# Row sums of a streamed matrix: 30 pieces added by accumulating DMAs, and split instead of multiplied in fp32

### What does this kernel compute?

```python
# x: 4096 x 128, adj: 4096 x 4096, fp32
def layer0(x, A):                       # a = alpha[0]
    A1 = a * A;  A1[i, i] += 1 - a
    deg = A1.sum(axis=1)                # the row sums of adj are needed here
    inv = where(deg == 0, 0, 1 / deg)
    return relu((inv[:, None] * A1 @ x) @ W.T + b)
def layer1(x, L):                       # Chebyshev terms, K = 5
    t = [x, L @ x]
    for _ in range(2, 5): t.append(2 * (L @ t[-1]) - t[-2])
    return einsum('kni,kio,k->no', stack(t), theta, coeff)
x = layernorm(x + layer0(x, adj))
x = layernorm(x + layer1(x, adj))
```

### Which lines change?

In each step from the third on (`DMA_FROM = 2`) the first pieces that are used once, up to six (`DMA_SUMS`), are marked `queued`: 6, 6, 6, 6, 4 and 2 in steps 2 to 7, 30 in all. A queued piece is no longer direct but split, and VectorE no longer adds it. GpSimd reads it a second time from HBM, by a DMA into a new buffer `queue_sum`: the first of a step overwrites it, the others accumulate, and each is issued once the one before has landed. At the end of the step GpSimd makes three additions instead of one. `half_sum` has one buffer instead of two, the raw slots go from eight to seven, and the DMA scratch doubles.

```diff
-RAW_SLOTS = 8
+RAW_SLOTS = 7
+DMA_FROM, DMA_SUMS = 2, 6
...
+        once = pc["s"] == 0 and not pc["twice"]
+        queued = steps[pc["g"]].setdefault("queued", [])
+        pc["queued"] = once and pc["n"] >= DMA_FROM and len(queued) < DMA_SUMS
+        if pc["queued"]:
+            queued.append(pc)
+        pc["direct"] = once and not pc["queued"]
...
-        half_sum = sb("half_sum", [P, 2, BLK])
+        queue_sum = sb("queue_sum", [P, PW])
+        half_sum = sb("half_sum", [P, BLK])
...
-                    if old["s"] == 0:
+                    if old["s"] == 0 and not old["queued"]:
                         sp.wait_ge(summed, in_sum[i - RAW_SLOTS])
...
+            queued = 0
             for st in steps[:NB]:
                 g = st["g"]
-                pool.wait_ge(summed, in_sum[st["last"]])
-                if g >= 2:
-                    pool.wait_ge(deg_done, g - 1)
-                nc.gpsimd.tensor_tensor(half_sum[:, g % 2, :], col_sum[:, g % 2, 0:BLK], col_sum[:, g % 2, BLK:PW],
-                                        ALU.add).then_inc(halved, 1)
+                mine = [q for q in queue_sums if q[0] == g]
+                for k, (_, n, m, part_of) in enumerate(mine):
+                    if queued:
+                        pool.wait_ge(queue_added, 16 * queued)
+                    if k == 0:
+                        if g >= 1:
+                            pool.wait_ge(halved, g)
+                        pool.dma_start(queue_sum[:], a_pieces[n, m, part_of]).then_inc(queue_added, 16)
+                    else:
+                        pool.dma_start(queue_sum[:], a_pieces[n, m, part_of], accum_op=ALU.add).then_inc(queue_added, 16)
+                    queued += 1
+                half = half_sum[:]
+                if g >= 1:
+                    pool.wait_ge(deg_done, g)
+                if mine:
+                    pool.wait_ge(queue_added, 16 * queued)
+                    link(nc.gpsimd.tensor_tensor(half, queue_sum[:, 0:BLK], queue_sum[:, BLK:PW], ALU.add))
+                    pool.wait_ge(summed, in_sum[sum_last[g]])
+                    link(nc.gpsimd.tensor_tensor(half, half, col_sum[:, g % 2, 0:BLK], ALU.add))
+                    nc.gpsimd.tensor_tensor(half, half, col_sum[:, g % 2, BLK:PW], ALU.add).then_inc(halved, 1)
+                else:
+                    pool.wait_ge(summed, in_sum[sum_last[g]])
+                    nc.gpsimd.tensor_tensor(half, col_sum[:, g % 2, 0:BLK], col_sum[:, g % 2, BLK:PW],
+                                            ALU.add).then_inc(halved, 1)
...
-                if pc["s"] == 0:
+                if pc["s"] == 0 and not pc["queued"]:
                     k = pc["g"]
...
-    nc = bacc.Bacc("TRN2", target_bir_lowering=False, num_devices=1, dynamic_dma_scratch_size=1024)
+    nc = bacc.Bacc("TRN2", target_bir_lowering=False, num_devices=1, dynamic_dma_scratch_size=2048)
```

More of the change, by code:

```diff
@@ L56, in plan_pieces @@
                 blocks += [(g, n, m, twice) for m in before]
-    pieces = [dict(s=steps[g]["s"], g=g, n=n, m=m, part=q, twice=twice, direct=steps[g]["s"] == 0 and not twice)
-              for g, n, m, twice in blocks for q in range(PPB)]
+    pieces = [dict(s=steps[g]["s"], g=g, n=n, m=m, part=q, twice=twice) for g, n, m, twice in blocks for q in range(PPB)]
     count = {True: 0, False: 0}
     for pc in pieces:
+        once = pc["s"] == 0 and not pc["twice"]
[4 more added lines that the diff above has]
+        pc["direct"] = once and not pc["queued"]
         pc["at"] = count[pc["direct"]]
@@ L143, in graph_layers @@
     split = [h for h, pc in enumerate(pieces) if not pc["direct"]]
-    in_sum = {}
+    in_sum, sum_first, sum_last = {}, {}, {}
+    adds = 0
     for h, pc in enumerate(pieces):
-        if pc["s"] == 0:
-            first = h == steps[pc["g"]]["first"]
-            in_sum[h] = h - pc["g"] + (1 if first else 0)
+        if pc["s"] == 0 and not pc["queued"]:
+            g = pc["g"]
+            adds += g in sum_first
+            in_sum[h] = adds + (g not in sum_first)
+            sum_first.setdefault(g, []).append(h)
+            sum_last[g] = h
+    queue_sums = [(pc["g"], pc["n"], pc["m"], pc["part"]) for pc in pieces if pc["queued"]]
     FINAL = (SWEEPS - 1) * NB
@@ L202, in graph_layers @@
         summed, halved, pool_chain = sem("summed"), sem("halved"), sem("pool_chain")
+        queue_added = sem("queue_added")
         dve_chain = sem("dve_chain")
@@ L378, in split_lo @@
                 dve.wait_ge(raw_in[i % RAW_SLOTS], raw_due(i))
-                if pc["s"] == 0:
+                if pc["s"] == 0 and not pc["queued"]:
                     k = pc["g"]
-                    acc, first = col_sum[:, k % 2, :], steps[k]["first"]
-                    if i == first + 1:
+                    acc, first = col_sum[:, k % 2, :], sum_first[k][0]
+                    if i == sum_first[k][1]:
                         if k >= 2:
@@ L613, in degrees @@
                 for t in range(MT):
-                    ins = nc.tensor.matmul(p_deg[:, t:t + 1], half_sum[:, g % 2, t4(t)], ones[:], start=True, stop=True)
+                    ins = nc.tensor.matmul(p_deg[:, t:t + 1], half_sum[:, t4(t)], ones[:], start=True, stop=True)
                 ins.then_inc(deg_done, 1)
```

### Where does the old version spend its time?

One profiled execution on the slowest core, in us unless ns is written; L12 is line 12 of the kernel. 1 busy time (PEld: TensorE's weight loads), 2 busy tenths in 40 slices (PEclk: granted clock), 3 DMA queues, 4 the chain that ended last, 5 costly groups with the idle time before them and its releaser, 6 DMA issues.

```text
span 999.1 us, 12452 instructions
## 1 busy us (share of the span) xinstructions
PE 978.8 (98%) x4144; PEld 749.8 (75%) x4144; DVE 692.6 (69%) x859; ACT 416.6 (42%) x482; POOL 17.5 (2%) x15
## 2 busy tenths in 40 slices
PE   8999999999997999999999999999999999999997
PEld 3455666777786788888878888887788888888885
DVE  5999988999895665555476555455765455488984
ACT  2132323334344344444344444434444444458763
POOL 0000000000000000000000000000000000000000
PEclk9999999999998999999999999999999999999999
DMA  9987776746574566666666666555666666579991
GB/s 346 389 282 237 240 250 208 261 164 234 209 241 143 189 205 201 205 204 199 201 207 215 209 199 203 193 208 176 230 208 195 221 197 207 192 231 332 360 385 58
DMA packets 67069, 225.68 MB, mean 226 GB/s; under 512 B 7232, under 2 KB 11584, under 8 KB 67008
## 3 DMA queue, kind: packets, MB, share of 16 engines
q1 hardware_dynamic: 62784, 222.79, 65.0%
q10 hardware_dynamic: 4224, 2.10, 0.7%
HBM read 222.76 MB, written 2.10 MB: 225 GB/s over the span
## 4 chain that ended last, share of the span: by engine, by line
PE 91%; DVE 4%; DMA 3%; ACT 1%; issue 1%; DVEq 0%; SPq 0%; ACTq 0%
PE p_cur L587 16%; PE p_cur L589 15%; PE p_cur L588 15%; PE p_next L587 10%; PE p_next L589 10%; PE p_next L588 10%; PE p_cur L572 8%; PE p_theta L643 3%; DMA raw<-a_pieces 3%; DVE col_sum L389 2%; PE p_turn L632 1%; PE p_rows L655 1%; PE p_rows L656 1%; ACT a_hi L301 1%; PE p_deg L614 1%
## 5 line engine op out<-in xcount | busy, mean ns | idle before, releaser
L395 DVE TENSOR_TENSOR a_lo<-raw,a_hi 128x1024 fp32r<-128x1024 f32 x344 | 413.8, 1223 | 208.3 <-ACT a_hi L301 205.7
L301 ACT ACTIVATE a_hi<-raw 128x1024 fp32r<-128x1024 f32 x344 | 353.7, 1055 | 380.9 <-PE p_next L589 322.0
L587 PE MATMUL p_cur<-a_hi,v_hi 128*128 128x512 f32 x688 | 281.9, 410 | 2.0 <-DVE v_lo L492 0.8
L589 PE MATMUL p_cur<-a_hi,v_lo 128*128 128x512 f32 x688 | 269.1, 391 | 0.0
L588 PE MATMUL p_cur<-a_lo,v_hi 128*128 128x512 f32 x688 | 269.0, 391 | 0.0
L587 PE MATMUL p_next<-a_hi,v_hi 128*128 128x512 f32 x448 | 189.6, 423 | 0.2
L589 PE MATMUL p_next<-a_hi,v_lo 128*128 128x512 f32 x448 | 175.0, 391 | 0.0
L588 PE MATMUL p_next<-a_lo,v_hi 128*128 128x512 f32 x448 | 174.4, 389 | 0.0
L587 PEld LDWEIGHTS p_cur<-a_hi,v_hi 128*128 128x128 f32 x688 | 129.9, 189 | 35.9 <-issue 7.7
L588 PEld LDWEIGHTS p_cur<-a_lo,v_hi 128*128 128x128 f32 x688 | 130.0, 189 | 31.8 <-issue 6.2
L589 PEld LDWEIGHTS p_cur<-a_hi,v_lo 128*128 128x128 f32 x688 | 129.8, 189 | 27.7
(11 more groups left out here) (55 smaller groups left out, 321.6 us busy)
## 6 DMA issues: line engine op xcount, KB each, us to landing
raw<-a_pieces SPq DMA_DIRECT2D x416, 512.0 KB, 4.3
yt<-x_nat SPq DMA_DIRECT2D x8, 256.0 KB, 9.6
vt<-x_t SPq DMA_DIRECT2D x8, 256.0 KB, 3.9
out<-nat ACTq DMA_DIRECT2D x8, 256.0 KB, 7.2
th<-theta SPq DMA_DIRECT2D x1, 320.0 KB, 10.8
wt<-w_t SPq DMA_DIRECT2D x1, 64.0 KB, 10.3
bb<-b SPq DMA_DIRECT2D x1, 64.0 KB, 10.5
al<-alpha SPq DMA_DIRECT2D x1, 0.5 KB, 8.7
```

The costliest lines, as they stand in the source:

```text
L301: nc.scalar.activation(a_hi[:, slot(i), :], raw[:, i % RAW_SLOTS, :], ACT.Copy).then_inc(hi_ready, 1)
L395: nc.vector.tensor_tensor(a_lo[:, slot(i), :], raw[:, i % RAW_SLOTS, :], a_hi[:, slot(i), :].bitcast(F32), ALU.subtract).then_inc(lo_ready, 1)
L587: nc.tensor.matmul(bank[:], vh, hi, start=starts and t == 0, stop=False)
L589: ins = nc.tensor.matmul(bank[:], vl, hi, start=False, stop=ends and t == PT - 1)
```

### How long did it take before?

| what | value |
|---|---|
| time of the profiled execution; its span | 1000.86 us; 999.1 us |
| busy, whole span | TensorE 978.8, VectorE 692.6, ScalarE 416.6, GpSimd 17.5 us |
| 25 to 50 us | TensorE busy 24.92, VectorE 23.75 us, DMA 389 GB/s |
| 75 to 100 us | TensorE 25.00, VectorE 24.13 us, DMA 237 GB/s |
| 125 to 150 us | TensorE 25.00, VectorE 21.13 us, DMA 250 GB/s |
| 175 to 200 us | TensorE 25.00, VectorE 22.67 us, DMA 261 GB/s |
| 225 to 250 us | TensorE 25.00, VectorE 23.96 us, DMA 235 GB/s |
| 300 to 325 us | TensorE 19.67, VectorE 14.06 us, DMA 142 GB/s |
| VectorE, line 395 (split), mean of one | 1223 ns |
| VectorE's first use of the degrees of step 3 | 141.24 us |
| a 512 KB load of a piece, issue to landing, median | 4.3 us |

### What was expected?

The prediction took TensorE to bound the kernel from the third step on: about 1000 us, less 9.7 us for the split, plus 2 to 3 us for VectorE and the lost raw slot, gave 993 us, range 989 to 1026.

### Did it help?

Slower: a run takes 4.6% more time than it did.

The kernel after takes 1047.57 us (median; 1044.62 to 1048.87), the one before 1000.21 us beside it: a ratio of 1.0463, 95% interval 1.0451 to 1.0475. The forecast was 993 us, in a range of 989 to 1026 us.

A forecast was written before the change was run, and what follows sets the result against it.

The forecast's parts named there:

- TensorE's gain from splitting 30 pieces: TensorE: six split matmuls take 1.39 us against 1.71 us for a direct piece, 0.32 us less, 9.7 us over 30.
- 2 to 3 us that the forecast set aside: Allowance added to the time for VectorE slowed beside GpSimd's additions and for the lost raw slot.
- its reserve: VectorE's 19 us of idle between 75 and 300 us, of which twelve more GpSimd additions may take 10 us.
- The chain: Steps 2 to 5: six DMAs in succession, then three additions of 2.2 us, awaited by TensorE's degree matmuls; just fits.
- its budget: Steps 2 to 5: about 149 us for 24 DMAs and 30 us of additions, 5.0 us per DMA.
- the length of a link: GpSimd's DMAs: 4.5 to 5 us each, alone in their queue, from a plain load's 4.3 us behind others.
- The forecast's own case for the other side: DMA also reads its target, 1.35 us more: 5.7 us each, chain 17 us late, about 1007 us; slower 0.43.

### Why was the prediction wrong?

The main cause of the measured outcome: the six DMAs that GpSimd issues one after the other in a step take longer than the step, and TensorE, whose degree matmuls need their sum, stood still for 43.9 us in four waits and ran at 1.2 GHz for some microseconds behind each. With every one of the 30 DMAs left in place but with TensorE not waiting for their sum, the kernel took 997.5 us; with the DMAs left out it took 992.3 us; with the DMAs and the wait for them, 1047.6 us. (In the first two of these the pieces added by DMA are missing from the row sums.)

- **TensorE's gain from splitting 30 pieces instead of multiplying them in fp32, forecast as 9.7 us, was nearly right.** With the change made in all but its DMAs, the kernel took 992.27 us against 1000.73 us, 8.5 us less. The 1.2 us that are missing stand against 2 to 3 us that the forecast set aside for VectorE and the lost raw slot.
- **VectorE was forecast to lose its reserve to GpSimd's added additions and nearly keep up; that was right.** In the run without the DMAs it was busy for 226.7 of 235 us, with a mean of 1348 ns for a split that took 1218 ns before, and TensorE had no wait of over 2 us for it in the sweep's steps 2 to 7. Over the whole span it was busy for 699.2 us against 692.6, 6.6 us more where up to 10 were forecast.
- **The chain was found, and its budget was about right in total.** The forecast said that each DMA must wait for the one before, that TensorE's degree matmuls wait for the additions behind the last, and that about 149 us stand open for steps 2 to 5: 24 links of 5.0 us and 30 us of additions. (A link is one DMA, from its issue to the next instruction on GpSimd.) From the first issue of step 2 to the first of step 6 the kernel took 199.3 us, and TensorE waited 43.9 us. With four DMAs per step instead of six that round took 158.1 us, and TensorE waited 6.1 us; with plain copies instead of accumulating DMAs, 170.6 and 19.0 us. The round less the wait is 152 to 155 us in all three. The additions and issues between the chains took 18 us instead of 30, as VectorE stood still beside them.
- **The step that failed is the length of a link: "I estimate 4.5 to 5 us, alone in its queue".** A link took 7.55 us (181.3 us for the 24 of steps 2 to 5), 2.55 us more than the budget allowed. The forecast built it on the 4.3 us of a raw load, as if a queue of its own made up for what else the DMA has to do and to share. Two things lengthen it.
  - An accumulating DMA takes the 16 DMA engines twice as long as a plain copy of the same size: 3.02 us against 1.53 us each. With plain copies in the same chain a link took 6.19 us, 1.36 us less, and the time fell to 1018.4 us. The other 1.2 us over the budget stay with plain copies; how they divide between the traffic and the issue no run isolates. The Trainium skill's page "Collectives: The Full Stack" (section "The bandwidth ceiling: the fold count and why AG ≠ RS ≠ AR") says of a reduce-scatter step that it is slower for its two source reads and not for the addition; the doubled engine time agrees, though no row here shows the second read itself.
  - A queue of its own did not keep the raw loads away. The plain copy that opens a step landed in 3.7 us behind a wait, when the raw loads had paused, and in 9.0 us beside them. The two windows, 131 and 367 GB/s in all, stand below; 131 GB/s over 3.99 us is the 512 KB of the copy itself. The Trainium skill's page "DMA: Bandwidth & Descriptors" (section "Issuing engines are not separate DMA queues") says that DMAs of all engines run on the same 16 and interleave; these rows agree.
- **The forecast's own case for the other side, that a DMA also reads its target, was the right one, and too small.** It was put at 5.7 us a link, 17 us late, 1007 us: the second read alone, with the traffic of the raw loads named but not priced. (1007 is 1000 less 9.7 plus 17; the 2 to 3 us for VectorE and the raw slot are not in it.) Measured were 7.55 us and 43.9 us.
- **A term was missing: the clock.** TensorE's granted clock was 0.50 of full speed for 6 to 7 us after each wait, which cost some 12 us in all and used up the whole gain of the split.

The windows of the kernel after from the issue of the first DMA of step 2 to the next one, and of step 3 (window, its length, busy us of PE, PEld, DVE, ACT and POOL, granted clock, DMA share, GB/s):

```profile
64.64:73.90 9.26, 8.07 (x36) 5.85 (x35) 8.73 (x10) 4.72 (x7) 0.73 (x1) 1.00 0.96 367
...
120.48:124.47 3.99, 3.99 (x14) 3.41 (x15) 2.38 (x8) 0.00 (x0) 0.59 (x2) 0.50 0.43 131
```

### What carries over to other kernels?

A chain of dependent DMAs is to be priced by its links: issue, landing beside the traffic that runs there anyway, and twice the engine time where it accumulates; then its length is held against the stretch at whose end somebody needs it. Here 5.0 us a link would have fitted, by the forecast's budget, and 7.55 us cost 5%, while four links of 7.64 us in a step left one wait of 6.1 us. And a wait of the bounding engine is to be priced with the slow clock that may follow it: here about 3 us for each of the four stops, of 3.6 to 18.8 us.

### What did the runs show of the hardware that was not expected?

- A wait of 3.6 us brought TensorE's clock down as a wait of 18.8 us did: the matmuls behind each followed at 0.43 instead of 0.23 us for 5.3 us (213.58 to 218.85 us behind the short one, 121.74 to 127.01 us behind the long one). Not every wait did: around one of 1.2 us in the same kernel the granted clock stayed at 1.00 (66 to 72 us).
- The issue of an accumulating DMA kept GpSimd for 0.86 us, of a plain copy in the same place for 0.53 us.
- An addition on GpSimd took 1.26 us while VectorE stood still in TensorE's waits, and 2.1 us beside a busy VectorE. In the kernel before, the VectorE addition that met it took 2.03 instead of 1.22 us, so both slow down.
